# Mixture, attention, mixture on 8 cores: a down product with its values stationary, its sum added straight to the residual, norms completed before transposing, and angles loaded apart

### What is the reference?

```python
x = x + 0.5 * ffn(layernorm(x))
x = x + attn(layernorm(x))
x = x + 0.5 * ffn(layernorm(x))

def ffn(x):                                   # tokens x 128
    scores = sigmoid(x @ router_w.T)          # 64 experts, 8 groups
    # 4 best groups by the sum of their two best (scores + bias), then 8 best experts of those
    combine = scores of the 8, normed to a sum of 1, times 2.5
    routed = sum_e combine[:, e] * (relu(x @ up_w[e])**2 @ down_w[e])     # 64 wide each
    shared = relu(x @ shared_up_w)**2 @ shared_down_w                     # 256 wide
    return routed + shared

def attn(x):
    h = x_normed * ln_w + ln_b
    q, k, v = heads of h @ w_q, h @ w_kv      # 16 heads of 8, q and k turned by rope (sin, cos of theta)
    t = 1 + s + s*s/2, s = k.q / sqrt(8)
    return (t / sum(t) @ v) @ w_o
```

### What does the change do?

- The down product takes the hidden values r as the stationary operand, 128 tokens at a time, and the weights as the moving one: four products of 128 columns for a step instead of two of 256. ACC then holds tokens on the partitions. One VectorE instruction adds twice its value to x; ScalarE's copy and the two transposes of each unit's output are gone, and the next unit's first down waits for that VectorE instruction. All weights are halved to make up for the factor 2.
- For units 1 to 3 the norm is completed (subtract and scale) before x is transposed, so the reciprocal, its spread, its transpose and its copy are left to unit 0, the sigmoid is one instruction, and the shared step (p = 0) of those units has no VectorE multiplication: the factor is in the square's scale. xn comes after the eight small operations of rsqrt.
- The angles and theta have a load of their own, second on ScalarE's queue, and GpSimd waits for that one. The tables are transposed earlier, in another bank.
- The loads of the weights are cut in other pieces, and all places and interleavings are another list.

```diff
--- before.py
+++ after.py
@@ -37,7 +37,7 @@
 PAIRS = NC // PAIR
 UNITS = 2 * CB
 STEPS = UNITS * PAIRS
-PIECES = [(0, 2), (2, 10), (10, 18), (18, 26), (26, 34)]
+PIECES = [(0, 2), (2, 6), (6, 14), (14, 24), (24, 34)]
 
 NH, NR = 3, 30
 
@@ -47,40 +47,37 @@
 
 
 DOWNS_BEFORE = (
-    0, 0, 0, 0, 0, 0, 0, 1, 1, 1, 1, 1, 2, 3, 4, 5, 6, 7, 8, 9, 10, 11, 13, 14, 15, 16, 17, 18, 19,
-    20, 21, 23, 24, 25, 34, 34, 34, 34, 34, 35, 35, 35, 35, 35, 36, 40, 43, 44, 45, 46, 47, 49, 50,
-    51, 51, 52, 53, 54, 55, 56, 57, 58, 59, 60, 61, 62, 63, 64,
+    0, 0, 0, 0, 0, 0, 0, 1, 1, 1, 1, 1, 2, 3, 4, 5, 6, 7, 8, 11, 12, 13, 14, 15, 16, 17, 18, 19, 20,
+    22, 23, 24, 27, 30, 34, 34, 34, 35, 35, 35, 35, 35, 35, 35, 39, 42, 43, 44, 45, 46, 47, 48, 49,
+    50, 51, 52, 53, 54, 55, 56, 57, 58, 59, 60, 61, 62, 63, 64,
 )
 SQUARES_BEFORE = (
-    0, 1, 2, 2, 3, 4, 5, 6, 7, 8, 9, 10, 11, 12, 12, 13, 14, 15, 16, 17, 18, 19, 22, 23, 24, 25, 26,
+    0, 1, 1, 2, 3, 4, 5, 7, 7, 7, 7, 7, 7, 8, 10, 11, 12, 13, 14, 17, 19, 21, 22, 23, 24, 25, 26,
     27, 28, 29, 30, 31, 32, 33, 34, 35, 36, 37, 38, 39, 40, 41, 42, 43, 44, 45, 46, 47, 48, 49, 50,
     51, 52, 53, 54, 55, 56, 57, 58, 59, 60, 61, 62, 63, 64, 65, 66, 67,
 )
 PE_SIDE = {
-    0: "xT:0 router:0", 1: "shared:0", 2: "xT:1", 4: "router:1", 9: "shared:1", 11: "ccT:0", 34: "ccT:1",
-    44: "tables:0", 46: "out:0", 53: "hT:0", 55: "kv:0 q:0", 59: "state:0.0 shift:0 state:0.1", 60: "sums:0 outp:0",
-    62: "atT:0", 63: "y:0", 65: "xT:2", 66: "router:2", 67: "shared:2", 69: "out:1", 78: "hT:1",
-    79: "ccT:2 q:1 kv:1", 80: "shift:1", 82: "state:1.0", 83: "state:1.1 sums:1", 84: "outp:1", 87: "atT:1",
-    88: "y:1", 91: "xT:3", 93: "router:3", 99: "shared:3", 105: "ccT:3", 133: "out:2", 136: "out:3",
+    0: "xT:0 router:0", 1: "shared:0", 8: "xT:1", 10: "router:1", 11: "ccT:0", 28: "tables:0", 29: "ccT:1",
+    50: "hT:0", 52: "kv:0 q:0", 56: "shift:0 state:0.0", 57: "state:0.1 sums:0", 58: "outp:0", 61: "atT:0",
+    62: "y:0", 67: "xT:2", 68: "router:2", 75: "hT:1", 77: "q:1 kv:1", 78: "ccT:2", 79: "shift:1", 80: "state:1.0",
+    81: "state:1.1", 82: "sums:1 outp:1", 85: "atT:1", 86: "y:1", 92: "xT:3", 94: "router:3", 105: "ccT:3",
 }
 ACT_SIDE = {
-    0: "xT:0 sig:0", 1: "shared:0", 2: "high:0", 3: "xT:1", 5: "high:1", 14: "shared:1", 18: "root:0", 23: "sig:1",
-    25: "high:2", 26: "high:3", 28: "high:4", 30: "sines:0", 42: "root:1", 52: "acc:0", 53: "tables:0", 62: "hT:0",
-    64: "v:0 keys:0", 67: "sq:0", 68: "sums:0 atT:0 xT:2 sig:2 shared:2 acc:1", 82: "hT:1", 83: "root:2",
-    86: "v:1 sq:1", 88: "keys:1", 90: "sums:1", 92: "atT:1", 94: "xT:3", 96: "sig:3", 102: "shared:3", 106: "acc:2",
-    107: "root:3", 136: "acc:3",
+    0: "xT:0 sig:0", 1: "shared:0", 3: "high:0", 5: "high:1", 13: "xT:1", 15: "high:2", 16: "root:0", 17: "high:3",
+    18: "high:4", 19: "sig:1", 26: "sines:0", 33: "tables:0", 34: "root:1", 58: "hT:0", 60: "v:0 keys:0",
+    62: "sq:0", 64: "sums:0", 66: "atT:0", 68: "xT:2 sig:2", 78: "hT:1", 83: "v:1", 84: "root:2 sq:1", 85: "keys:1",
+    88: "sums:1", 90: "atT:1", 95: "xT:3", 97: "sig:3", 108: "root:3",
 }
 DVE_SIDE = {
     0: "norm:0 scale:0.0 scale:0.1 split:0 norm:1 route:0.0",
-    1: "route:0.1 split:1 route:0.2 scale:1.0 route:0.3 scale:1.1 route:0.4 low:0 route:0.5 low:1", 6: "route:1.0",
-    7: "low:2", 8: "low:3", 9: "low:4", 10: "route:1.1", 11: "route:1.2", 12: "route:1.3", 13: "route:1.4",
-    14: "route:1.5", 27: "xo:0 anorm:0.0", 28: "anorm:0.1", 29: "anorm:0.2", 31: "k:0", 32: "kf:0 q:0",
-    33: "state:0.0",
-    34: "qf:0.0 qf:0.1 state:0.1 at:0 x2:0 norm:2 scale:2.0 scale:2.1 split:2 route:2.0 route:2.1 xo:1 route:2.2",
-    35: "anorm:1.0 route:2.3 anorm:1.1 route:2.4 anorm:1.2 route:2.5", 36: "q:1 k:1", 37: "kf:1 qf:1.0",
-    38: "qf:1.1", 39: "state:1.0", 41: "state:1.1", 45: "at:1", 46: "x2:1 norm:3 scale:3.0 scale:3.1",
-    47: "split:3", 48: "route:3.0", 49: "route:3.1", 50: "route:3.2", 51: "route:3.3 route:3.4 route:3.5",
-    67: "xo:2", 68: "xo:3",
+    1: "route:0.1 scale:1.0 route:0.2 scale:1.1 route:0.3 low:0 route:0.4 split:1 route:0.5 low:1 low:2",
+    3: "low:3", 4: "low:4", 5: "route:1.0", 6: "route:1.1", 7: "route:1.2", 8: "route:1.3", 9: "route:1.4",
+    10: "route:1.5", 24: "xo:0", 25: "anorm:0.0", 26: "anorm:0.1", 27: "anorm:0.2", 29: "k:0", 30: "q:0 kf:0",
+    32: "qf:0.0 qf:0.1 state:0.0 state:0.1 at:0", 33: "x2:0 norm:2 scale:2.0 scale:2.1",
+    34: "split:2 xo:1 anorm:1.0 route:2.0 anorm:1.1 route:2.1 anorm:1.2 route:2.2 route:2.3 route:2.4 route:2.5 q:1 k:1",
+    36: "kf:1", 37: "qf:1.0", 38: "state:1.0", 39: "qf:1.1", 40: "state:1.1", 44: "at:1",
+    45: "x2:1 norm:3 scale:3.0 scale:3.1", 47: "split:3", 48: "route:3.0", 49: "route:3.1", 50: "route:3.2",
+    51: "route:3.3 route:3.4 route:3.5 xo:2", 68: "xo:3",
 }
 
 def merged(first, second, before):
@@ -122,7 +119,8 @@
 
 
 ROUTER_IN = (P, E, E)
-ATTN_IN = (2 * D, 2 * D, D, (ND - 1) * P, VW, 1, 1, KT, KT, KT, 1)
+ATTN_IN = (2 * D, 2 * D, D, (ND - 1) * P, VW, 1, 1)
+ANGLES_IN = (KT, KT, KT, 1)
 
 
 def bc(ap, axis, shape):
...
@@ -291,7 +290,7 @@
 
 
         H = [banks[:, i].rearrange("p (k t) -> p k t", k=PAIR) for i in range(NH)]
-        ACC = banks[:, 3, 0:T]
+        ACC = banks[:, 3, 0:T].rearrange("p (s d) -> p s d", s=BS)
         SIDE = [banks[:, 4 + i] for i in range(4)]
...
 
         def act_square(act, n):
+            q, p = divmod(n, PAIRS)
             act.wait_ge(S["relu"], n + 1)
-            nc.scalar.activation(r[:, n % NR], r[:, n % NR], ACT.Square).then_inc(S["squared"], 1)
+            nc.scalar.activation(r[:, n % NR], r[:, n % NR], ACT.Square, scale=0.5 if p == 0 and q else 1.0)\
+                .then_inc(S["squared"], 1)
 
         def dve_weigh(dve, n):
+
             q, p = divmod(n, PAIRS)
-            dve.wait_ge(S["root" if p else "shared"], q + 1)
+            if p == 0 and q:
+                return
+            if n == 0:
+                dve.wait_ge(S["shared"], 1)
+            else:
+                dve.wait_ge(S["root"], q + 1)
             dve.wait_ge(S["squared"], n + 1)
-            weights = bc((root if p else root_shared)[:, q % CB], 1, [P, PAIR, T])
+            weights = bc(root[:, q % CB] if n else root_shared[:], 1, [P, PAIR, T])
             nc.vector.tensor_tensor(r[:, n % NR], r[:, n % NR], weights, ALU.mult).then_inc(S["weighted"], 1)
 
         def pe_down(pe, n):
             q, p = divmod(n, PAIRS)
-            pe.wait_ge(S["weighted"], n + 1)
+            if p == 0 and q:
+                pe.wait_ge(S["squared"], n + 1)
+            else:
+                pe.wait_ge(S["weighted"], n + 1 - q)
             if p == 0 and q > 0:
-                pe.wait_ge(S["acc"], q)
+                pe.wait_ge(S["xo"], q)
             for k in range(PAIR):
                 c = p * PAIR + k
                 if q == 0 and c in starts:
                     pe.wait_ge(load_of[f"down{starts.index(c)}"], 16)
-                i = nc.tensor.matmul(ACC, down_raw[:, c], r[:, n % NR, k], start=c == 0, stop=c == NC - 1)
+                for s in range(BS):
+                    i = nc.tensor.matmul(ACC[:, s], r[:, n % NR, k, s * P:(s + 1) * P], down_raw[:, c],
+                                         start=c == 0 and s == 0, stop=c == NC - 1 and s == BS - 1)
             i.then_inc(S["down"], 1)
 
 
 
         def dve_norm(dve, own, q):
-
 
             ve, b = nc.vector, q % CB
             own.ready()
@@ -413,21 +423,26 @@
             for s in range(BS):
                 i = ve.bn_aggr(out=mv[:, s], in_=stats[:, s])
             own.done(i)
-            ve.tensor_tensor(xn[:, b], x_in(q), mv[:, :, 0:1].to_broadcast([P, BS, D]), ALU.subtract)\
-                .then_inc(S["xn"], 1)
+            if q == 0:
+                ve.tensor_tensor(xn[:, b], x_in(q), mv[:, :, 0:1].to_broadcast([P, BS, D]), ALU.subtract)\
+                    .then_inc(S["xn"], 1)
             own.last(ve.tensor_scalar(variance[:, q], mv[:, :, 1], EPS, None, ALU.add))
 
         def dve_scale(dve, own, q, half):
-            ve = nc.vector
+            ve, b = nc.vector, q % CB
             rsqrt(ve, own, rstd[:, q], scale_tmp[:], variance[:, q], half)
             if half == 0:
                 return
             own.ready()
-            own.done(ve.reciprocal(inverse[:, q], variance[:, q]))
-            if q:
-                dve.wait_ge(S["sharedT"], q)
-            ve.tensor_scalar(spread[:], bc(inverse[:, q], 2, [P, BS, P]), 0.5, None, ALU.mult)\
-                .then_inc(S["spread"], 1)
+            if q == 0:
+                own.done(ve.reciprocal(inverse[:], variance[:, 0]))
+                ve.tensor_scalar(spread[:], bc(inverse[:], 2, [P, BS, P]), 0.25, None, ALU.mult)\
+                    .then_inc(S["spread"], 1)
+                return
+            for s in range(BS):
+                i = ve.tensor_scalar(xn[:, b, s], x_in(q)[:, s], mv[:, s, 0:1], rstd[:, q, s:s + 1],
+                                     ALU.subtract, ALU.mult)
```

(138 more changed lines are left out.)

### What did one profiled run look like?

The page is one execution under the profiler, slowest core; times in us unless marked ns, Lnnn a source line. Parts: engine busy times, 40 slices in busy tenths (PEclk is TensorE's granted clock), DMA queues, the critical chain, the costliest instruction groups (busy, mean ns, idle before and its releaser), DMA issues.

```text
span 157.9 us, 2579 instructions; the slowest of 8 cores (156.3 to 157.9 us)
## 1 busy us (share of the span) xinstructions
PE 145.5 (92%) x876; PEld 132.0 (84%) x876; DVE 103.6 (66%) x367; ACT 99.3 (63%) x191; POOL 15.9 (10%) x32
## 2 busy tenths in 40 slices
PE   7769999960999999999999999999999999999991
PEld 7568878950989999999988988899999999999980
DVE  0898689992608468678147986997489855535341
ACT  3379999806858878670003899810358688787830
POOL 1000039987000000000000000000000000000000
PEclk9999999998579999999999999999999999999999
DMA  5999920000000000000000000000000000000000
GB/s 131 234 295 307 343 101 0 0 0 0 0 0 4 0 0 2 0 4 0 0 0 0 4 0 2 0 0 4 0 0 0 6 0 2 0 0 4 0 33 33
DMA packets 2317, 5.97 MB, mean 38 GB/s; under 512 B 256, under 2 KB 1152, under 8 KB 2304
## 3 DMA queue, kind: packets, MB, share of 16 engines
q1 hardware_dynamic: 2016, 5.54, 11.5%
q10 hardware_dynamic: 288, 0.26, 0.5%
HBM read 5.54 MB, written 0.26 MB: 37 GB/s over the span
## 4 chain that ended last, share of the span: by engine, by line
PE 68%; DMA 9%; POOL 8%; ACT 4%; SPq 4%; issue 3%; DVE 1%
PE banks L398 32%; DMA attn_b<-attn_in 9%; PE banks L367 7%; PE banks L368 7%; PE banks L369 7%; POOL th L798 4%; PE banks L748 4%; SPq L851 4%; PE banks L713 3%; ACT r L376 3%; PE banks L693 2%; PE banks L615 1%; POOL attn_b L807 1%; ACT L815 1%; PE banks L721 1%
## 5 line engine op out<-in xcount | busy, mean ns | idle before, releaser
L398 PE MATMUL banks<-r,down_raw 128*128 128x256 f32 x272 | 70.9, 386 | 0.4 <-DVE r L387 0.4
L387 DVE TENSOR_TENSOR r<-r,root 128x512 f32<-128x512 f32 x64 | 43.1, 689 | 29.8 <-ACT r L380 20.9
L376 ACT ACTIVATE r<-banks 128x512 f32<-128x512 f32 x68 | 41.0, 604 | 22.4 <-PE banks L369 21.4
L398 PEld LDWEIGHTS banks<-r,down_raw 128*128 128x128 f32 x272 | 48.5, 194 | 5.2 <-DVE r L387 0.8
L380 ACT ACTIVATE r<-r 128x512 f32<-128x512 f32 x68 | 43.5, 641 | 1.3
L367 PE MATMUL banks<-xT_hi,up_hi 128*128 128x256 f32 x102 | 37.5, 368 | 5.4 <-ACT r L376 5.4
L368 PE MATMUL banks<-xT_lo,up_hi 128*128 128x256 f32 x102 | 29.3, 287 | 0.0
L369 PE MATMUL banks<-xT_hi,up_lo 128*128 128x256 f32 x102 | 29.2, 287 | 0.0
L367 PEld LDWEIGHTS banks<-xT_hi,up_hi 128*128 128x128 f32 x102 | 19.8, 194 | 7.3 <-ACT r L376 6.0
L368 PEld LDWEIGHTS banks<-xT_lo,up_hi 128*128 128x128 f32 x102 | 19.9, 195 | 1.1
L369 PEld LDWEIGHTS banks<-xT_hi,up_lo 128*128 128x128 f32 x102 | 19.9, 195 | 0.0
(11 more groups left out here) (136 smaller groups left out, 139.3 us busy)
## 6 DMA issues: line engine op xcount, KB each, us to landing
up_raw<-up_w SPq DMA_DIRECT2D x4, 512.0 KB, 8.8
down_raw<-down_w SPq DMA_DIRECT2D x4, 512.0 KB, 12.7
attn_b<-attn_in SPq DMA_DIRECT2D x1, 673.5 KB, 14.9
out<-x SPq DMA_DIRECT2D x2, 128.0 KB, 2.0
router_b<-router_in ACTq DMA_DIRECT2D x1, 128.0 KB, 3.1
x<-x SPq DMA_DIRECT2D x1, 128.0 KB, 2.9
x<-x ACTq DMA_DIRECT2D x1, 128.0 KB, 4.1
up_raw<-up_w SPq DMA_DIRECT2D x1, 128.0 KB, 3.7
```

Of the source, the lines that this page charges most:

```text
L376: nc.scalar.activation(r[:, n % NR], H[n % NH], ACT.Relu).then_inc(S["relu"], 1)
L387: nc.vector.tensor_tensor(r[:, n % NR], r[:, n % NR], weights, ALU.mult).then_inc(S["weighted"], 1)
L398: i = nc.tensor.matmul(ACC, down_raw[:, c], r[:, n % NR, k], start=c == 0, stop=c == NC - 1)
```

### How long did it take before?

| what | before |
|---|---|
| time, median of 3 | 159.59 us |
| the profiled execution: its time, its span | 159.74 us, 157.9 us |
| PE, PEld busy | 145.5 us (92%), 132.0 us (84%) |
| DVE, ACT, POOL busy | 103.6 us (66%), 99.3 us (63%), 15.9 us (10%) |
| spans of the 8 cores, granted clock | 156.3 to 157.9 us, 0.974 to 0.986 |
| down product L398, PE | 272 instructions, 70.9 us busy |
| up products L367, L368, L369, L363, PE | 374 instructions |
| load of attn_b, issue to landing | 14.9 us, issued at 7.3 us |

### Did it help?

Run time went down by 5.4%.

The changed kernel takes 151.28 us (median of 4 runs, 150.84 to 151.65) against 159.66 us before; the ratio is 0.946, 95% interval 0.941 to 0.951. The forecast was 151.3 us, in a range of 148.6 to 154.6.

A forecast was written before the change was run, and what follows sets the result against it. TensorE was taken to bound the kernel, nearly always busy outside start, tail and one gap. 159.6 - 5.2 - 2.5 - 1.3 - 0.9 - 0.5 + 2.1 + 0.5 = 151.8, less 0.5: 151.3 us, range 148.6 to 154.6.

The forecast's parts named there:

- The gap goes, 5.2 us off, and the half clock after it, 2.5 us off: TensorE at 32 to 40 us: 5.2 us empty would go, and the following stretch at clock 0.50, 2.5 us.
- GpSimd starts at 6 us, works 14.7 us and ends at 21: GpSimd's chain, angles loaded early: begins about 6 us, ends about 21, before ScalarE reaches the sines at about 25.
- The new down product costs 2.1 us by its instructions: Down product on TensorE: 544 instructions at 0.112 us against 272 at 0.216, 60.9 against 58.8 us, 2.1 more.
- the way to a slower kernel: Down product: loads of fresh r not hidden, 0.15 us an instruction, 21 us more, about 172 us; slower given 0.04.
- Twelve transposes leave, 1.3 us: TensorE's stream: six transposes of the output and six of the reciprocal leave, 0.11 us each, 1.3 us off.
- VectorE and ScalarE lose work, 0.5 us off: Whole kernel: 0.5 us less for the work that VectorE and ScalarE lose, taking 151.8 to 151.3 us.
- The tail loses 0.9 us: Kernel's end: the copy and last transposes go, 0.39 + 0.45 us and their hand-overs, 0.9 us off.
- The start gains 0.5 us by the smaller second piece: Kernel's start: the smaller second piece of the up weights starts early steps sooner, 0.5 us off.
- Later norms are covered by down products: Before the transpose of the second layer's x: the later norm puts about 1.7 us, which downs should cover.
- 0.5 us for the wait on VectorE's add: Allowance of 0.5 us added for the later norm, the wait for VectorE's residual add and an imperfect list together.
- the main term: TensorE's gap at 32 to 40 us, called the first and largest term: 5.2 us off.

### Why was the prediction right?

The main cause of the 8.4 us is the wait of ScalarE for GpSimd. In the kernel before, the sines stood in ScalarE's list ahead of further relus, their input came from 14.7 us of GpSimd's work that began only when the last load had landed (22.3 us), and ScalarE stood 5.9 us for it, so that TensorE (PE) ran out of work. With nothing but the angles' own early load added to the kernel before, the 5.2 us in which PE stood idle and the half clock behind them were gone, and the median core's stretch from its first to its last down product fell from 137.7 to 129.7 us. Moving only the sines to a later place of ScalarE's list, with the load as it was, took gap and half clock away as well (159.4 to 153.4 us). Taking only the early load out of the changed kernel brought a gap of 3.5 us and the half clock back, and 5 to 6 us (151.3 to about 157.0 us). The early load alone leaves the kernel at 153.7 us; the other 2.4 us go with first down products that start at 15.1 us at the latest, where with the early load alone they started at up to 19.8 us, and with a tail of 3.0 instead of 4.0 us.

The steps of the prediction, one by one:

- *The gap goes, 5.2 us off, and the half clock after it, 2.5 us off.* Right: 8.0 us measured where 7.7 were forecast. The clock followed gaps elsewhere too. On one core of the kernel before with early angles behind the second x, PE waited 2.9 us for a load until 10.6 us, and its mean grant from 12 to 16 us was 0.58; after 3.5 us without work in the changed kernel with late angles it was 0.50, the 1.2 GHz level, for 4 us, and 1.00 again from 44 us under work. Not every short wait did it: with the new product's add late, PE waited 2.5 us, and the grant fell on two cores and stayed at 1.00 on the other six. The Trainium skill, "TensorE: Matmul & The Clock Gate", Part 1, says that the throttled state is the default and activity releases it; the rows in which it was 0.50 after a gap and came back under work agree.
- *GpSimd starts at 6 us, works 14.7 us and ends at 21.* It started at 5.5 and ended at 12.3, so it took 6.8 us. The step failed in its size: 14.7 us was not GpSimd's own time, as in the kernel before one 128x1 addition alone took 6.10 us beside a busy VectorE, against 0.19 us in the changed kernel. It did no harm, as ScalarE comes to the sines not at the forecast 25 us but at 29.6 (in the kernel before at 31.1); with either figure the wait goes.
- *The new down product costs 2.1 us by its instructions.* 544 instructions at 0.111 us are 60.4 us against 58.8: 1.6 us. Fresh values as stationary operand are hidden under 128 columns; the way to a slower kernel, 0.15 us an instruction, did not happen. The Trainium skill, "TensorE: Matmul & The Clock Gate", section "Back-to-back issue gap", has about 81 ns as the sustained spacing of matmuls of 128 columns in a stream with weight loads, and N/2.4 + 2.5 ns for one alone, by estimate 55.8 ns. An fp32 instruction here takes 0.111 us, more than either, and the measurement decides.
- *Twelve transposes leave, 1.3 us.* Not seen in full. The kernel before with early angles needed 129.7 us for PE's stretch; with the new product as well, less six transposes, 131.3. That is 1.6 us more, where the measured 1.6 for the product less 0.7 for six transposes would be 0.9. The rest of the change takes 0.4 us off again, to 130.9. For product, all transposes and allowances together the prediction had +0.8 us, and the runs show +1.2.
- *VectorE and ScalarE lose work, 0.5 us off.* No run shows this term. Their busy times fell by 1.7 and 2.3 us, but TensorE sets the time, and the stretch in which it works came out longer than forecast, not shorter.
- *The tail loses 0.9 us.* It lost 1.2, from 4.2 to 3.0 us after the start of the last down product.
- *The start gains 0.5 us by the smaller second piece.* The gain was small: the first down product starts at 14.3 to 15.1 us, before 14.1 to 15.9. What the prediction did not see is what the smaller piece is for. In the kernel before with early angles and its 512 KB piece, the first down product started at up to 19.8 us on one core, and the time stopped at 153.7 us. The changed kernel given the old pieces again took 153.6 us, though on another chip, with PE waiting 1.1 to 2.5 us for that piece on every core. The time is that of the slowest core, so a delay in the start of one core costs in full. The piece is not the only cause of the late starts: the second x, behind the angles on its queue, took 7.5 to 9.3 us to land instead of 3.5 to 4.6, and on the core that started at 19.8 us the early up products ran at half the pace, which nothing in its profile explains. The changed kernel transposes the second x later in TensorE's list, and can wait for it.
- *Later norms are covered by down products.* Right: PE has no wait at the second layer's transposes of x; its one wait after 25 us is 0.6 us for the second attention's normed input.
- *0.5 us for the wait on VectorE's add.* In the changed kernel it is zero, but only by the place in the list. In the kernel before with early angles and the new product PE waited 2.5 us for the add, and the kernel took 156.7 us; with the add three places earlier in VectorE's list the wait was gone, and it took 154.5 us.

The total hit within 0.1 us, which is luck beyond the main term: the errors of +0.4 for PE's work, -0.3 for gap and clock, -0.3 for the tail and +0.3 for the start nearly cancel, and the spread between the cores is of the same size.

What stays open: how much time the new pieces give by themselves. The runs that changed only them were on a chip where the kernel before took 156.9 us, and in the one that added them to the kernel before with early angles the mean granted clock of six cores was between 0.83 and 0.93 from 16 to 32 us without an idle PE. The list and the norms were not tried alone, so how the rest of the gain divides between pieces, list and norms is not shown.

### What carries over to other kernels?

Look at what an engine waits for inside its own list before counting what the bottleneck executes: one ScalarE instruction placed ahead of its data cost 8 us of 160, and two remedies that have nothing in common, an earlier load and a later place, each removed it. Price a gap of TensorE as its length plus half of the time that it then runs at half clock: here 5.2 + 2.5 us, and 8.0 came back. In a start where every engine waits for loads, look at every core, since the slowest sets the time; a 24.5 KB load put ahead of another on a queue made that one land some 4 us later here, and smaller first pieces of the weights went with shorter waits for them; and when a sum goes straight from PSUM to the residual, move its reader up in the reader's list, as the bank is held until then.

### What did the runs show of the hardware?

GpSimd was held up while VectorE worked without a pause. One addition of 128x1 took 6.10 us in the kernel before (6.03 with only the sines later in the list), where the same addition took 0.19 us in the changed kernel. The same time of both engines (start us, us, engine, line, operation):

```profile
24.84 6.10 POOL L798 TENSOR_TENSOR th<-th 128x1 f32<-128x1 f32 x1
...
24.90 0.67 DVE L387 TENSOR_TENSOR r<-r,root 128x512 f32<-128x512 f32 x1
25.49 1.22 DVE L344 TENSOR_TENSOR up_lo<-up_raw,up_hi 128x1024 fp32r<-128x1024 f32 x1
26.63 0.69 DVE L387 TENSOR_TENSOR r<-r,root 128x512 f32<-128x512 f32 x1
27.23 1.22 DVE L344 TENSOR_TENSOR up_lo<-up_raw,up_hi 128x1024 fp32r<-128x1024 f32 x1
28.36 0.69 DVE L387 TENSOR_TENSOR r<-r,root 128x512 f32<-128x512 f32 x1
28.97 1.22 DVE L344 TENSOR_TENSOR up_lo<-up_raw,up_hi 128x1024 fp32r<-128x1024 f32 x1
30.10 0.69 DVE L387 TENSOR_TENSOR r<-r,root 128x512 f32<-128x512 f32 x1
30.70 0.18 DVE L496 TENSOR_TENSOR gsc<-best_in 128x16 f32<-128x16 f32 x1
30.92 0.24 DVE L499 MAX8 g<-gsc 128x8 f32<-128x8 f32 x2
```

VectorE ran seven large operations on two SBUF operands without a pause from 24.9 to 30.7 us, and GpSimd's addition ended at 30.9. In the changed kernel with late angles, VectorE had a 1.19 us MAX8 group at 25.84 in between, and GpSimd's small operations at 25.74, 26.05, 26.32 and 26.62 took 0.19 to 0.22 us each. The Trainium skill, "SBUF — State Buffer", section "Who interferes with whom", states that a VectorE instruction with two SBUF inputs contends with a GpSimd instruction that reads SBUF; the trace agrees, 6.10 against 0.2 us. The same 20 instructions up to the sines took 6.8 us when they ran ahead of that stretch, 10.5 us in the changed kernel with late angles, and 14.7 us in the kernel before. With only the sines later in the list, one GpSimd instruction in this stretch took 6.01 to 6.10 us on each of the eight cores, and not always the same one. No run changed VectorE's work alone; the link is read from the times.
